# Queries and keys projected in three single-pass products, with weights and tokens split on the chip

## The chip, the cores and the metric

The kernel runs on the 8 cores of one Trainium2 chip. Each core runs the whole first half of the work (attention and gated layer over all 4 batches) and then its own eighth of the rest; no core waits for another. The time is the device time of the slowest core, in microseconds (us). A core has a tensor engine (PE; its weight loads are shown as PEld), a vector engine (DVE), a scalar engine (ACT), GpSimd (POOL) and a queue of SyncE (SP) that issues every transfer of this kernel. The engines run beside each other and are tied by semaphores that the program sets and waits for by hand.

## What is computed

The reference has four residual layers, each `x + layernorm(f(layernorm(x)))`. The change is in the first, causal attention with rotary embedding over 4 batches of 1024 tokens, 16 heads of 64:

```
q = einsum('btd,od->bto', x, wq)   # x (4,1024,128) normalised, wq and wk (1024,128)
k = einsum('btd,od->bto', x, wk)
v = einsum('btd,od->bto', x, wv)
q, k = apply_rotary_emb(q), apply_rotary_emb(k)
probs = softmax(where(causal, q k^T * 64**-0.5, -inf))
out = einsum('bto,do->btd', (probs v), wo)
```

The others are a gated layer of width 384, an attention of 16 heads of 8 channels over 256-token groups, and an attention with a routed layer of 8 experts. All arrays are fp32.

## The kernel before

Heads go in pairs: 8 pairs a batch, `ALL` = 32 pairs in all, each a turn of the loop `for g in range(ALL - 1)` with one body on each engine. The order of the work is written out by hand on each engine; it is software-pipelined: while pair g is weighed, pair g+1 finds its maxima, pair g+2 gets its rotary embedding and pair g+3 is projected.

- **PE, `pair(g)`**: `project(g, j)` makes one of four products (queries or keys, j // 2, and a half of 512 tokens, j % 2) as one fp32 matmul of 128x128 weights with 512 columns, which the profile shows as two instructions. Products 0 and 1 of pair g+3 stand at the turn's end, 2 and 3 of pair g+2 after `weigh` of steps 0 and 1. `max_visit` makes the scores from which maxima are taken, `scores` the ones for the exponentials, `weigh` multiplies probabilities with values, `sum_keys` sums the probabilities, `project_out(b, half)` is the output projection of a batch. Products, visits and sums share two PSUM banks called `ms`, so each of them waits until DVE or ACT has read what was there. `project_out(b, 0)` stands at the end of turn 8(b+1)+1 and the other half one turn later.
- **DVE**: `turn(g, (step, j), ...)` does the rotary embedding: step 0 multiplies a product out of PSUM with cosines and sines, 1 shuffles, 2 adds. `visits` reduces the scores to maxima, `query_low_parts` subtracts the rounded queries from the exact ones, `invert_sums` and `scale_out(g - 1)` divide the previous pair's output by its sums.
- **ACT**: exponentials, and copies out of PSUM: `high_part` (rounded queries and keys), `drain_av`, `drain_sums`, `values`, `minus_maxima`.
- **POOL**: `add_keys` adds probabilities up over key tiles, from `drain_sums` of the turn on, in instructions of 0.3 to 2.4 us one after the other.
- **SP**, per turn, in this order: four sums to rows (`sums_to_rows(g-1)`), the query and key weights of pair g+3 (`load_wqk0`), the inverses to memory and back, spread over 64 rows each, to `inv` (`spread_inverses(g-1)`), the value weights of pair g+2 (`load_wv0`), and the maxima of pair g+1 as two rows of the tile `MR` (`max_rows`). A wait in this queue holds up all that stands behind it. `MR` is the last operand of `scores(g+1, 0, 1)` on PE, the products that the profile calls `ops,ones_row`.

Precision is kept by splitting: a value is written as float32r (the "high part"), the difference to it is the "low part", and scores are three products of high and low parts. `project` alone was left in fp32. The weights went to the tile `w0` and tokens came from `xT`.

Of the kernel before, what the change touches and what calls it, by code (L numbers as in the profile page):

```python
# [26 lines left out]
P = 128  # L27
# [8 lines left out]
SLOTS = PAIRS + 3  # L36
# [102 lines left out]
def block_program(nc, x_in, early, masks, late, rope, wl0, wffn, wmoe, out):  # L139
    with ExitStack() as ctx:  # L140
# [13 lines left out]
        w0 = sb("w0", [P, 3, P])  # L154
# [20 lines left out]
        with ExitStack() as first:  # L175
            ops0 = first.enter_context(nc.sbuf_tensor("ops0", [P, 14, T], F32R))
            p_more = first.enter_context(nc.sbuf_tensor("p_more", [P, 2, 2, T], F32))
        parts = sb("parts", [P, 16, T], F32R)
# [5 lines left out]
        MR = ops0[:, 12, :]  # L184
        head_rows = [slice(0, 64), slice(64, P)]
# [9 lines left out]
        area = sb("area", [P, 13824 + SLOTS * T])  # L195
# [14 lines left out]
        sums = cut(13312, CH)  # L210
# [61 lines left out]
        gates_of = lambda b, f: outT[:, (ALL + f) % SLOTS] if b == 0 else hT[:, f]  # L272
# [9 lines left out]
        loaded, x0_loaded, x_loaded = sem("loaded"), sem("x0_loaded"), sem("x_loaded")  # L282
        wqk0_loaded, wv0_loaded, rows0_loaded = sem("wqk0_loaded"), sem("wv0_loaded"), sem("rows0_loaded")
# [57 lines left out]
        def _(sp):  # L341
            def load_wqk0(g):
                sp.dma_start(w0[:, 0:2].rearrange("p k c -> p (k c)"), wl0[g % PAIRS][:, 0:2 * P]).then_inc(
                    wqk0_loaded, DMAS)

            def load_wv0(g):
                sp.dma_start(w0[:, 2], wl0[g % PAIRS][:, 2 * P:3 * P]).then_inc(wv0_loaded, DMAS)
# [37 lines left out]
            sp.wait_ge(rope_done, 2 * CHUNKS)  # L385
# [4 lines left out]
            sp.wait_ge(rope_done, 2 * 2 * CHUNKS)  # L390
            load_wqk0(2)
            for g in range(ALL):
                if g > 0:
                    sums_to_rows(g - 1)
                if g + 3 < ALL:
                    sp.wait_ge(rope_done, 2 * CHUNKS * (g + 3))
# [31 lines left out]
        def _(pe):  # L428
# [48 lines left out]
            def project(g, j):  # L477

                kind, c = divmod(j, CHUNKS)
                if j == 0:  # L480
                    pe.wait_ge(wqk0_loaded, DMAS * (g + 1))
                    pe.wait_ge(xT_ready, 2 * (batch_of(g) + 1))
                nc.tensor.matmul(take(j % 2), w0[:, kind, :], xT[:, batch_of(g) % 2, c * CH:(c + 1) * CH],  # L483
                                 start=True, stop=True).then_inc(full_dve, 1)

            def values(g):
                pe.wait_ge(wv0_loaded, DMAS * (g + 1))
                for k in range(2):
                    to = take(k, by=(values_ready, 2 * g + k + 1))
                    for i in range(4):  # L490
                        mm = nc.tensor.matmul(to[:, i * P:(i + 1) * P],
                                              xT[:, batch_of(g) % 2, (4 * k + i) * P:(4 * k + i + 1) * P],
                                              w0[:, 2, :], start=True, stop=True)
# [66 lines left out]
            def weigh(g, kt, c):  # L560
# [3 lines left out]
                if kt == 0:  # L564
# [4 lines left out]
                    if c == 0 and g > PAIRS and g % PAIRS in (2, 3):  # L569
                        pe.wait_ge(out_drained, 2 * (batch_of(g) - 1) + g % PAIRS - 1)  # L570
# [20 lines left out]
            def project_out(b, half):  # L591
# [3 lines left out]
                if b < B - 1:  # L595

                    pe.wait_ge(av_free, 2 * (PAIRS * (b + 1) + half + 1) + 1)
                    pe.wait_ge(rows_ready, PAIRS * (b + 1) + half + 3)
# [17 lines left out]
            def pair(g):  # L616
# [34 lines left out]
                if g > PAIRS and g % PAIRS in (1, 2):  # L651
                    project_out(batch_of(g) - 1, g % PAIRS - 1)
# [353 lines left out]
        def _(act):  # L1006
# [4 lines left out]

            def high_part(g, n):
# [78 lines left out]
            def pair(g):  # L1091
                for kt, c in UNITS:
# [3 lines left out]
                    if (kt, c) == (0, 0) and g > PAIRS and g % PAIRS in (2, 3):  # L1096
                        drain_out(batch_of(g) - 1, g % PAIRS - 2)
# [4 lines left out]
                    if (kt, c) == (1, 0) and g > PAIRS and g % PAIRS in (3, 4):  # L1102
                        normalise_out(batch_of(g) - 1, g % PAIRS - 3)
# [16 lines left out]
            drain_x(0)  # L1120
            for n in range(2):
                high_part(0, n)
            high_differences(0)
            values(0)
            minus_maxima(0)
            for n in range(2):
                high_part(1, n)
            high_differences(1)
# [209 lines left out]
        def _(pool):  # L1338
# [75 lines left out]
            for g in range(ALL):  # L1414
                if g > PAIRS and g % PAIRS in (4, 5):
                    add_out(batch_of(g) - 1, g % PAIRS - 4)
# [9 lines left out]
                if g > PAIRS and g % PAIRS in (2, 3):  # L1426
# [75 lines left out]
        def _(dve):  # L1502
# [77 lines left out]

            def query_low_parts(g):
# [71 lines left out]
            dve.wait_ge(consts_done, 3)  # L1653
            turn(0, *TURN_ORDER)
            query_low_parts(0)
            visits(0, *range(len(VISITS)))
            turn(1, *TURN_ORDER)
            query_low_parts(1)
            visits(1, *range(EARLY_VISITS))
            turn(2, (0, 0), (0, 1))  # L1660
            dve.wait_ge(x_loaded, DMAS)
            for g in range(ALL - 1):
                half_out = g > PAIRS and g % PAIRS in (2, 3)
# [18 lines left out]
                if g + 2 < ALL:  # L1682
                    query_low_parts(g + 2)
                if half_out:
                    half = g % PAIRS - 2
# [5 lines left out]
                if half_out:  # L1691
                    if half > 0:
                        dve.wait_ge(normed, 2 * (batch_of(g) - 1) + 1)
                    elif batch_of(g) > 1:
                        dve.wait_ge(xn_ready, batch_of(g))
# [373 lines left out]
```

## Time and profile before

| | |
|---|---|
| median of 3 runs | 1507.15 us (1506.81 to 1531.26) |
| the profiled execution | 1507.26 us |
| its span, slowest core (core 6) | 1505.5 us |
| spans of the 8 cores | 1501.9 to 1505.5 us |
| busy: PE, DVE, POOL, ACT | 89%, 71%, 63%, 48% |

The profiled execution's time is 1.8 us over its span and lies 0.1 us from the median, so that sums made against the trace carry over. The loop over pairs fills some 1000 us of the span, from about 75 to 1080 us. Times of rows below are microseconds from the span's start on core 6.

### The profile page before, as it was taken

The page shows a single profiled execution, that of the slowest core. Times are in us where ns is not written, and L with a number is a line of the kernel's source. Part 1 is how long each engine was busy: PE and PEld are TensorE (multiplying, and loading weights), DVE is VectorE, ACT ScalarE, POOL GpSimd, SP SyncE. Part 2 cuts the span into 40 slices and gives each one's busy share as a digit, 9 for nine tenths or more (in the row PEclk, how much of TensorE's full clock was granted, in tenths as well). Part 3 has the DMA queues.
Part 4 walks back from the last instruction along what each step waited for, and adds up shares of the span by engine and source line. Part 5 has one row for each costly group of instructions (what it writes and reads, how often), then busy time and mean ns, then how long its engine had stood idle before and what let it go on. Part 6 is the DMA issues. An engine that isn't in the chain of part 4 may idle for free. (4 is left out here: it accounts for less than half of the span.)

```text
span 1505.5 us, 27866 instructions; the slowest of 8 cores (1501.9 to 1505.5 us)
## 1 busy us (share of the span) xinstructions
PE 1339.8 (89%) x10568; PEld 789.3 (52%) x10568; DVE 1062.9 (71%) x1779; ACT 721.9 (48%) x1095; POOL 941.1 (63%) x734
## 2 busy tenths in 40 slices
PE   3599999999999999999999999999997569996396
PEld 1255555555665555565555566555475245553164
DVE  4778888888779888778988867985346565662523
ACT  1044545454445554445654444555556456664032
POOL 1168888888779888777988767998543333320000
PEclk9599999999999999999999999999999679997598
DMA  4000110001000001000011000011131000000000
GB/s 114 6 7 21 35 27 21 21 25 37 21 22 21 21 26 36 21 22 21 21 25 37 21 21 22 21 24 46 29 103 55 0 1 2 2 1 2 0 1 8
DMA packets 19973, 36.38 MB, mean 24 GB/s; under 512 B 3904, under 2 KB 13824, under 8 KB 19456
## 3 DMA queue, kind: packets, MB, share of 16 engines
q1 hardware_dynamic: 19840, 34.59, 8.2%
q8 instruction: 85, 1.39, 0.4%
q14 instruction: 48, 0.39, 0.1%
HBM read 33.50 MB, written 0.52 MB: 23 GB/s over the span
## 5 line engine op out<-in xcount | busy, mean ns | idle before, releaser
L1392 POOL TENSOR_TENSOR area<-area 128x640 f32<-128x640 f32 (+5 forms) x256 | 338.8, 1350 | 2.9 <-ACT area L1088 2.7
L1599 DVE TENSOR_REDUCE mxs<-ms 128x2 f32<-128x1024 f32 (+3 forms) x283 | 237.2, 866 | 75.8 <-PE ms L512 70.4
L547 PE MATMUL st<-ops 64*128 64x512 f32 (+3 forms) x2304 | 276.3, 357 | 13.5 <-ACT area L1088 9.8
L1088 ACT ACTIVATE area<-st 128x1024 f32<-128x1024 f32 (+3 forms) x256 | 197.7, 805 | 186.0 <-PE st L547 103.0
L547 PEld LDWEIGHTS st<-ops 64*128 64x128 f32 x2304 | 195.9, 185 | 137.5 <-issue 109.7
L1509 DVE TENSOR_TENSOR extra<-ms,area 128x1024 f32<-128x1024 f32 x128 | 153.8, 1222 | 71.3 <-PE ms L483 70.9
L573 PE MATMUL av<-area 128*64 128x512 f32 (+3 forms) x1024 | 196.9, 498 | 0.0
L1392 POOL TENSOR_TENSOR area<-area,p_more 128x768 f32<-128x768 f32 (+3 forms) x128 | 175.9, 1394 | 1.7 <-ACT p_more L1088 1.6
L1344 POOL TENSOR_TENSOR rstd<-var,neghalf 128x4 f32<-128x4 f32 (+3 forms) x29 | 33.7, 1163 | 197.3 <-DVE var L1526 184.4
L1008 ACT ACTIVATE ops<-area 128x1024 fp32r<-128x1024 f32 x96 | 101.5, 1057 | 107.1 <-DVE area L1509 77.3
L1599 DVE TENSOR_REDUCE mxs<-st 128x2 f32<-128x1024 f32 (+2 forms) x101 | 121.2, 1205 | 39.1 <-PE st L504 22.7
L483 PE MATMUL ms<-xT,w 128*128 128x512 f32 x256 | 141.0, 657 | 3.7 <-ACT xT L1008 1.7
L1088 ACT ACTIVATE p_more<-st 128x1024 f32<-128x1024 f32 (+2 forms) x128 | 98.8, 805 | 86.1 <-PE st L547 47.6
L504 PE MATMUL ms<-ops 64*128 64x512 f32 (+1 forms) x566 | 111.0, 406 | 14.8 <-ACT area L1008 5.8
L1509 DVE TENSOR_TENSOR area<-extra 128x512 f32<-128x512 f32 x128 | 113.8, 892 | 4.2
L1841 DVE TENSOR_REDUCE mxs<-ms 128x1 f32<-128x512 f32 x128 | 85.3, 688 | 43.7 <-PE ms L842 43.4
L1008 ACT ACTIVATE area<-ms 128x512 f32<-128x512 f32 (+1 forms) x99 | 58.9, 596 | 111.3 <-PE ms L587 77.9
L573 PE MATMUL av<-p_more,area 128*64 128x512 f32 (+3 forms) x512 | 100.2, 498 | 0.0
L1464 POOL TENSOR_TENSOR parts<-parts,area 128x512 fp32r<-128x512 f32 x32 | 40.6, 1277 | 89.4 <-ACT area L1227 89.1
L842 PE MATMUL ms<-parts 128*128 128x512 f32 x128 | 64.6, 530 | 33.0 <-POOL parts L1464 15.7
L1563 DVE STREAM_SHUFFLE extra<-extra 128x512 f32<-128x512 f32 x128 | 94.0, 737 | 0.0
L573 PEld LDWEIGHTS av<-area 128*64 128x64 f32 x1024 | 60.6, 136 | 51.1 <-issue 34.9
(202 smaller groups left out, 2353.7 us busy)
## 6 DMA issues: line engine op xcount, KB each, us to landing
area<-inverse SPq DMA_DIRECT2D x64, 256.0 KB, 3.9
area<-wmoe SPq DMA_DIRECT2D x8, 514.0 KB, 13.2
w<-wl SPq DMA_DIRECT2D x32, 128.0 KB, 2.4
w<-wl SPq DMA_DIRECT2D x32, 64.0 KB, 1.9
rows<-area SPq DMA_DIRECT2D x128, 2.0 KB
area<-late SPq DMA_DIRECT2D x1, 1622.5 KB, 9.3
x_all<-x_in SPq DMA_DIRECT2D x1, 1536.0 KB, 15.2
area<-rope SPq DMA_DIRECT2D x1, 1024.0 KB, 11.8
```

Of the source, the lines that this page charges most:

```text
L483: nc.tensor.matmul(take(j % 2), w0[:, kind, :], xT[:, batch_of(g) % 2, c * CH:(c + 1) * CH], start=True, stop=True).then_inc(full_dve, 1)
L504: last[h] = nc.tensor.matmul(to[:, h, off:off + width], QH[u][r, i * P:(i + 1) * P], KH[g % 2][r, c * CH:c * CH + width], start=True, stop ...
L547: last[h] = nc.tensor.matmul(st_pair[c][:, h, a - c * CH:CH], k[r], q[r, a:z], start=(kt == 0 and n == 0), stop=(n == len(products) - 1), ...
L573: mm = nc.tensor.matmul(av[h * C0:(h + 1) * C0, a:z], v0[:, g % 2, kt, h * C0:(h + 1) * C0], p0[(TILES * g + kt) % SPARE][:, h, a:z], star ...
L842: nc.tensor.matmul(next_bank((m_free, 2 * H1 * b + j + 1)), queries1[:, b, n, g, :], keys1[:, b % 2, n, c * CH:(c + 1) * CH], start=True, ...
L1008: return nc.scalar.activation(dst, src, ACT.Copy)
L1088: nc.scalar.activation(p0[(TILES * g + kt) % SPARE][:, :, a:z], st_pair[c][:, :, a - c * CH:CH], ACT.Exp, scale=SCALE0).then_inc(exps, 1)
L1392: done = nc.gpsimd.tensor_tensor(total[:, cols], total[:, cols], this[:, cols], ALU.add)
L1509: return nc.vector.tensor_tensor(dst, a, b, op)
L1563: nc.vector.stream_shuffle(turned[:, j % 2, 1], turned[:, j % 2, 1], SWAP).then_inc(dve_own, own.up())
L1599: last = nc.vector.tensor_reduce(columns[:, c if i >= 4 else 2, :, i], source[:, :, off:off + width], AX.X, ALU.max)
L1841: nc.vector.tensor_reduce(mx[:, c, column:column + 1], source, AX.X, ALU.max).then_inc(m_free, 1)
```

## The change

Queries and keys are projected as three float32r products into the same bank: high weights with high tokens, high weights with low tokens, low weights with high tokens. For this

- ACT copies the raw weights to float32r (`high_weights`, 128x256) and DVE subtracts (`low_weights`, two inputs in SBUF) once per pair; per batch `high_tokens` and `low_tokens` do the same with 128x1024 tokens. `project` waits for both low parts.
- The raw weights of pair g+3 now land in columns 512 to 767 of `inv`, and `sums` lies in its columns 0 to 511. So `load_wqk0(g)` waits for low weights of the pair before and for a `scale_out`, instead of for the rotary embedding, and the spread of inverses, which overwrites `inv`, waits in SP's queue for `low_weights` of this turn. `drain_sums` waits for the `scale_out` before it.
- `outT` has 10 slots instead of 11, and `project_out` with all that follows it comes one turn earlier: at the ends of turns 8(b+1) and 8(b+1)+1.

```diff
-SLOTS = PAIRS + 3
+SLOTS = PAIRS + 2
...
-        w0 = sb("w0", [P, 3, P])
+        w0 = sb("w0", [P, P])
...
+        XH, WH, WL = ops0[:, 13, :], halves[:, 0:2], halves[:, 2:4]
...
-        sums = cut(13312, CH)
+
+        sums, raw_weights = inv[:, 0:CH], inv[:, CH:CH + 2 * P]
...
             def load_wqk0(g):
-                sp.dma_start(w0[:, 0:2].rearrange("p k c -> p (k c)"), wl0[g % PAIRS][:, 0:2 * P]).then_inc(
+                if g > 0:
+                    sp.wait_ge(wl_ready, g)
+                if g > 4:
+                    sp.wait_ge(scaled, g - 4)
+                sp.dma_start(raw_weights, wl0[g % PAIRS][:, 0:2 * P]).then_inc(
                     wqk0_loaded, DMAS)
...
                     sp.wait_ge(scaled, g)
+                sp.wait_ge(wl_ready, min(g + 5, ALL))
                 sp.wait_ge(inv_stored, DMAS * (g + 1))
...
                 if j == 0:
-                    pe.wait_ge(wqk0_loaded, DMAS * (g + 1))
-                    pe.wait_ge(xT_ready, 2 * (batch_of(g) + 1))
-                nc.tensor.matmul(take(j % 2), w0[:, kind, :], xT[:, batch_of(g) % 2, c * CH:(c + 1) * CH],
-                                 start=True, stop=True).then_inc(full_dve, 1)
+                    pe.wait_ge(wl_ready, g + 1)
+                    pe.wait_ge(xl_ready, batch_of(g) + 1)
+                to, cols = take(j % 2), slice(c * CH, (c + 1) * CH)
+                for n, (w, x) in enumerate(((WH, XH), (WH, XL), (WL, XH))):
+                    mm = nc.tensor.matmul(to, w[:, kind, :], x[:, cols], start=(n == 0), stop=(n == 2))
+                mm.then_inc(full_dve, 1)
...
-                if g > PAIRS and g % PAIRS in (1, 2):
-                    project_out(batch_of(g) - 1, g % PAIRS - 1)
+                if g >= PAIRS and g % PAIRS in (0, 1):
+                    project_out(batch_of(g) - 1, g % PAIRS)
...
+            def high_weights(g):
+                act.wait_ge(wqk0_loaded, DMAS * (g + 1))
+                if g > 0:
+                    act.wait_ge(rope_done, 2 * CHUNKS * g)
+                copy(WH.rearrange("p k c -> p (k c)"), raw_weights).then_inc(wh_ready, 1)
...
                 if g > 0:
-                    act.wait_ge(sums_loaded, 4 * DMAS * g)
+                    act.wait_ge(scaled, g)
                 copy(sums, bank[1]).then_inc(sums_ready, 1)
...
+            def high_tokens(b):
+                act.wait_ge(xT_ready, 2 * (b + 1))
+                copy(XH, xT[:, b % 2]).then_inc(xh_ready, 1)
...
                         drain_av(g, 0)
+                    if (kt, c) == (4, 1) and g + 3 < ALL:
+                        high_weights(g + 3)
+                    if (kt, c) == (4, 1) and g % PAIRS == PAIRS - 3 and batch_of(g) + 1 < B:
+                        high_tokens(batch_of(g) + 1)
...
+            def low_weights(g):
+                dve.wait_ge(wh_ready, g + 1)
+                low, high_part = (w.rearrange("p k c -> p (k c)") for w in (WL, WH))
+                tt(low, raw_weights, high_part.bitcast(F32), ALU.subtract).then_inc(wl_ready, 1)
+
+            def low_tokens(b):
+                dve.wait_ge(xh_ready, b + 1)
+                tt(XL[:], xT[:, b % 2], XH.bitcast(F32), ALU.subtract).then_inc(xl_ready, 1)
...
                     query_low_parts(g + 2)
+                if g + 3 < ALL:
+                    low_weights(g + 3)
+                if g % PAIRS == PAIRS - 3 and batch_of(g) + 1 < B:
+                    low_tokens(batch_of(g) + 1)
```

On DVE the new subtraction stands late in each turn, between `query_low_parts` and the second reduction of maxima. Before (`ops<-area,ops` is `query_low_parts`, `mxs` the reductions, `area<-area` is `scale_out`, `extra<-ms,area` the multiplication of the next products):

```order
L1605 TENSOR_REDUCE mxs<-mxs 128x2x4 [waits max_free]
L1599 TENSOR_REDUCE mxs<-st 128x2 [waits max_full1,max_full0,rows_ready]
L1509 TENSOR_TENSOR ops<-area,ops 128x1024 [waits hi_done]
L1599 TENSOR_REDUCE mxs<-st 128x2 [waits max_full1,max_full0]
L1599 TENSOR_REDUCE mxs<-ms 128x2 [waits max_full1,max_full0]
...
L1509 TENSOR_TENSOR area<-area 128x1024 [waits av_free,inv_loaded]
L1509 TENSOR_TENSOR extra<-ms,area 128x1024 [waits rope_done,full_dve] x2
```

Now, at the same place:

```order
L1645 TENSOR_REDUCE mxs<-mxs 128x2x4 [waits max_free]
L1639 TENSOR_REDUCE mxs<-st 128x2 [waits max_full1,max_full0,rows_ready]
L1540 TENSOR_TENSOR ops<-area,ops 128x1024 [waits hi_done]
L1540 TENSOR_TENSOR halves<-area,halves 128x256 [waits wh_ready]
L1639 TENSOR_REDUCE mxs<-st 128x2 [waits max_full1,max_full0]
L1639 TENSOR_REDUCE mxs<-ms 128x2 [waits max_full1,max_full0]
...
L1540 TENSOR_TENSOR area<-area 128x1024 [waits av_free,inv_loaded]
L1540 TENSOR_TENSOR extra<-ms,area 128x1024 [waits rope_done,full_dve] x2
```

One row is new, `halves<-area,halves`, directly behind another subtraction with two inputs in SBUF.

In SP's queue no transfer changes its place, but their waits do. One turn before (`rows<-area` are the sums, `w<-wl` the weights, `ops<-mrows` the maxima):

```order
L364 DMA rows<-area 4x1x128 x3
L343 DMA w<-wl 128x256 [waits rope_done]
L369 DMA inverse<-rows 16x128 [waits inv_ready]
L374 DMA area<-inverse 64x1024 [waits inv_stored,scaled]
L374 DMA area<-inverse 64x1024
L347 DMA w<-wl 128x128 [waits values_ready]
L357 DMA ops<-mrows 1x8x128 [waits rows_ready]
```

Now:

```order
L377 DMA rows<-area 4x1x128 x3
L356 DMA area<-wl 128x256 [waits scaled,wl_ready]
L382 DMA inverse<-rows 16x128 [waits inv_ready]
L388 DMA area<-inverse 64x1024 [waits inv_stored,wl_ready,scaled]
L388 DMA area<-inverse 64x1024
L360 DMA w<-wl 128x128 [waits values_ready]
L370 DMA ops<-mrows 1x8x128 [waits rows_ready]
```

The weights no longer wait for the rotary embedding; the spread of inverses has the wait for `wl_ready` more, and the value weights and the maxima stand behind it.

## Rows read from the trace of the kernel before

**Rows 1.** Stretch of ten turns: us; busy of PE, PEld, DVE, ACT, POOL; granted clock; DMA.

```profile
300.00:600.00 300.00, 293.35 (x2478) 171.23 (x2476) 247.51 (x342) 150.12 (x220) 250.25 (x190) 1.00 0.10 26
```

**Rows 2.** Timeline of PE, one turn: start, duration, instruction [idle before <-releaser].

```profile
603.36 1.98 PE L483 MATMUL ms<-xT,w 128*128 128x512 f32 x4
...
607.02 0.50 PE L504 MATMUL ms<-ops 64*128 64x512 f32 x2 [0.15 <-DVE extra L1509]
...
609.62 1.06 PE L587 MATMUL ms<-area,ones 128*32 128x512 f32 x8
610.61 1.13 PE L483 MATMUL ms<-xT,w 128*128 128x512 f32 x2
611.67 1.33 PE L547 MATMUL st<-ops 64*128 64x512 f32 x12
...
617.95 0.39 PE L504 MATMUL ms<-ops 64*128 64x256 f32 x2
...
633.50 1.98 PE L483 MATMUL ms<-xT,w 128*128 128x512 f32 x4
635.32 7.31 PE L606 MATMUL av<-cst,area 128*128 128x128 f32 x64
```

**Rows 3.** Timeline of DVE, same turn.

```profile
604.52 2.35 DVE L1509 TENSOR_TENSOR extra<-ms,area 128x1024 f32<-128x1024 f32 x2 [1.50 <-PE ms L483]
...
615.18 1.48 DVE L1509 TENSOR_TENSOR area<-extra 128x512 f32<-128x512 f32 x1
616.58 1.22 DVE L1509 TENSOR_TENSOR extra<-ms,area 128x1024 f32<-128x1024 f32 x1
...
620.07 0.68 DVE L1509 TENSOR_TENSOR area<-extra 128x512 f32<-128x512 f32 x1
...
624.71 1.28 DVE L1509 TENSOR_TENSOR ops<-area,ops 128x1024 fp32r<-128x1024 f32 x1
626.78 1.23 DVE L1599 TENSOR_REDUCE mxs<-st 128x2 f32<-128x1024 f32 x1 [0.79 <-PE st L512]
...
631.95 1.22 DVE L1509 TENSOR_TENSOR area<-area 128x1024 f32<-128x1024 f32 x1
```

**Rows 4.** Two instructions of POOL in that turn, its timeline.

```profile
614.03 2.08 POOL L1386 TENSOR_TENSOR area<-area,p_more 128x896 f32<-128x896 f32 x1
...
624.85 2.29 POOL L1392 TENSOR_TENSOR area<-area,p_more 128x512 f32<-128x512 f32 x1
```

**Rows 5.** float32r products of 128 rows in the third layer's stage, timeline, and their reader.

```profile
1255.02 0.70 PE L862 MATMUL st<-parts 128*128 128x512 f32 x2
...
1255.56 0.40 PE L842 MATMUL ms<-parts 128*128 128x512 f32 x1
...
1256.00 0.69 DVE L1841 TENSOR_REDUCE mxs<-ms 128x1 f32<-128x512 f32 x1 [0.97 <-PE ms L842]
```

**Rows 6.** Timeline of SP's queue late in that turn.

```profile
623.42 1.15 SPq L374 DMA_DIRECT2D area<-inverse  x2
...
627.05 1.42 SPq L357 DMA_DIRECT2D ops<-mrows  x2
```

**Rows 7.** The page's transfers from issue to landing: KB each, median us.

```profile
area<-inverse SPq DMA_DIRECT2D x64, 256.0 KB, 3.9
...
inverse<-rows SPq DMA_DIRECT2D x32, 8.0 KB, 1.7
```

**Rows 8.** Timeline of PE around the next turn's first scores.

```profile
629.74 0.47 PE L504 MATMUL ms<-ops 64*128 64x512 f32 x2
630.57 0.96 PE L547 MATMUL st<-ops 64*128 64x512 f32 x6 [0.36 <-ACT p_more L1088]
631.34 0.42 PE L547 MATMUL st<-ops,ones_row 64*128 64x512 f32 x2
```

**Rows 9.** Timeline of ACT late in that turn.

```profile
624.14 0.81 ACT L1088 ACTIVATE area<-st 128x768 f32<-128x768 f32 x1 [0.90 <-PE st L555]
```

**Rows 10.** Timeline of DVE, four token statistics behind `query_low_parts` in a turn that has them.

```profile
218.36 0.86 DVE L1621 BATCH_NORM_STATS2 stats<-x_all 128x6 f32<-128x128 f32 x4
```

More of the change, by code:

```diff
@@ L177, in block_program @@
             p_more = first.enter_context(nc.sbuf_tensor("p_more", [P, 2, 2, T], F32))
+            first.enter_context(nc.sbuf_tensor("area_below_weights", [P, 13312], F32))
+            halves = first.enter_context(nc.sbuf_tensor("halves", [P, 4, P], F32R))
+            first.enter_context(nc.sbuf_tensor("area_below_tokens", [P, SLOTS * T], F32))
+            XL = first.enter_context(nc.sbuf_tensor("tokens_low", [P, T], F32R))
         parts = sb("parts", [P, 16, T], F32R)
@@ L194, in block_program @@
         extra = sb("extra", [P, 4 * CH])
-        area = sb("area", [P, 13824 + SLOTS * T])
+        area = sb("area", [P, 13824 + SLOTS * T + T])
         def cut(a, n):
@@ L492, in values @@
                                               xT[:, batch_of(g) % 2, (4 * k + i) * P:(4 * k + i + 1) * P],
-                                              w0[:, 2, :], start=True, stop=True)
+                                              w0[:], start=True, stop=True)
                     mm.then_inc(full_act, 1)
@@ L568, in weigh @@
                         pe.wait_ge(av_free, 2 * (g - 1) + c + 1)
[L569 to L570 removed]
+                    if c == 0 and g > PAIRS and g % PAIRS in (1, 2):
+                        pe.wait_ge(out_drained, 2 * (batch_of(g) - 1) + g % PAIRS)
                 last = kt == z // P - 1
@@ L595, in project_out @@
                 if b < B - 1:
-                    pe.wait_ge(av_free, 2 * (PAIRS * (b + 1) + half + 1) + 1)
-                    pe.wait_ge(rows_ready, PAIRS * (b + 1) + half + 3)
+                    pe.wait_ge(av_free, 2 * (PAIRS * (b + 1) + half) + 1)
+                    pe.wait_ge(rows_ready, PAIRS * (b + 1) + half + 2)
                     to = half1[0]
@@ L1095, in pair @@
                         drain_av(g - 1, 1)
-                    if (kt, c) == (0, 0) and g > PAIRS and g % PAIRS in (2, 3):
-                        drain_out(batch_of(g) - 1, g % PAIRS - 2)
+                    if (kt, c) == (0, 0) and g > PAIRS and g % PAIRS in (1, 2):
+                        drain_out(batch_of(g) - 1, g % PAIRS - 1)
                     if (kt, c) == (1, 0) and g > 0:
@@ L1120, in _ @@
             drain_x(0)
+            high_tokens(0)
+            high_weights(0)
             for n in range(2):
@@ L1124, in _ @@
             values(0)
+            high_weights(1)
             minus_maxima(0)
@@ L1127, in _ @@
                 high_part(1, n)
+            high_weights(2)
             high_differences(1)
@@ L1414, in _ @@
             for g in range(ALL):
-                if g > PAIRS and g % PAIRS in (4, 5):
-                    add_out(batch_of(g) - 1, g % PAIRS - 4)
+                if g > PAIRS and g % PAIRS in (3, 4):
+                    add_out(batch_of(g) - 1, g % PAIRS - 3)
                 for kt in range(1, TILES):
@@ L1425, in _ @@
                     key_low_parts(g + 2)
-                if g > PAIRS and g % PAIRS in (2, 3):
+                if g > PAIRS and g % PAIRS in (1, 2):
                     roots_and_shifts(4)
@@ L1653, in _ @@
             dve.wait_ge(consts_done, 3)
+            low_tokens(0)
+            low_weights(0)
             turn(0, *TURN_ORDER)
@@ L1656, in _ @@
             visits(0, *range(len(VISITS)))
+            low_weights(1)
             turn(1, *TURN_ORDER)
@@ L1659, in _ @@
             visits(1, *range(EARLY_VISITS))
+            low_weights(2)
             turn(2, (0, 0), (0, 1))
@@ L1662, in _ @@
             for g in range(ALL - 1):
-                half_out = g > PAIRS and g % PAIRS in (2, 3)
+                half_out = g > PAIRS and g % PAIRS in (1, 2)
                 next_tokens = g % PAIRS == PAIRS - 4 and batch_of(g) + 1 < B or g == ALL - 2
```

18 lines of the change are left out of this document (8 added, 10 removed).

## The prediction

> **What bounds the kernel now.** I went from the busy table to the timeline of PE, because PE is busy 89% of the span, and then followed each of its stops in a turn to the engine that ended it. The clock is no part of this: over ten turns the granted share is 1.00, which is 2.4 GHz [rows 1]. A turn without output projection lasts from 603.36 to 633.50, 30.14 us [rows 2], and others like it repeat that to some 0.1 us. PE looks full, but a projection is not only work of PE: it hands a bank to DVE, DVE multiplies it out of PSUM, and only then may the next visit write to `ms`. So I timed these loops.
>
> At the turn's end the product starts at 603.36 [rows 2], DVE starts on it at 604.52 after 1.50 us of idling for PE, and its two multiplications last 2.35 us [rows 3]. The next visit starts at 607.02 and the profile puts 0.15 us of idle time on that multiplication [rows 2]. From the multiplication on DVE is the late one: `sum_keys` at 609.62 waits for a reduction that follows it. So what counts for PE here is the hand-over, 604.52 - 603.36 = 1.16 us after the product's start, and not the product's length.
>
> The same holds for the product at 610.61. The third, one step later, meets another limit. DVE's addition at 615.18 has 128x512 elements and takes 1.48 us, where the next one at 620.07 takes 0.68 [rows 3]. In between lies an instruction of POOL that runs from 614.03 to 616.11 [rows 4]: 0.93 us from 615.18, and 0.55 us are left for the addition itself. The multiplication follows at 616.58 [rows 3], and the visit that needs it starts on PE at 617.95 [rows 2]. POOL's instruction hangs on `drain_sums`, so on `sum_keys`; from 609.62 to 617.95, 8.33 us, the turn runs at the pace of POOL and DVE.
>
> **Part by part.**
>
> The product itself. One fp32 product occupies PE for 611.67 - 610.61 = 1.06 us [rows 2]. Three float32r passes over 128 rows and 512 columns are not in this part of the trace, but the third layer has such passes: two last from 1255.02 to 1255.56, 0.54 us, so three last about 0.81 [rows 5]. PE alone saves 0.25 us a product, or some 0.37 if the first pass pays only a changeover (0.23 for each further one, an estimate); 1.0 to 1.5 us a turn. But the reader of a third pass starts at 1256.00, 0.98 us after the first pass [rows 5], against 1.16 now. So at the turn's end I count 0.18 us. The second product gains as much, and loses it again: its reduction comes earlier, the addition meets the same instruction of POOL, and ends at 616.66 as before. The third gains nothing, since DVE is busy with that addition until 616.58. Bounds: 0 and 1.5 us a turn; I take 0.18. Products end 29 turns; 6 of them will have an output projection behind them, which hides DVE's part. There PE's own time counts: 635.32 - 633.50 = 1.82 us for two products [rows 2], against six passes at 0.23 to 0.27 us, so 0.2 to 0.45, and I take 0.3. Sum: 23 x 0.18 + 6 x 0.3 = 5.9 us gained.
>
> `high_weights` on ACT: 128x256, under a third of the 0.81 us that ACT needs for 128x768, plus a start, some 0.4 us. It falls in the 0.90 us in which ACT waits for PE [rows 9]; without that cover 0.4 us would go to the exponentials.
>
> `low_weights` on DVE. It is an addition of half the width of that at 620.07 (0.68 us), so between 0.28 (half of 0.55) and 0.42 us of its own. It stands right behind `query_low_parts`, which ends at 625.99, and in the trace DVE idles 0.79 us there, until 626.78 [rows 3]. In a plain turn it is therefore hidden, if it starts at once. But an instruction of POOL recorded from 624.85 lasts until 627.13 [rows 4], 2.29 us for 512 columns, because it too had to wait for DVE's subtraction. If POOL goes next, `low_weights` ends at 627.13 + 0.28 = 627.41; if DVE keeps going, at about 626.35. No pair of such subtractions behind one another is in the trace with POOL at work; the nearest row is the addition at 615.18, which waited for POOL to end, so I take 627.41. The Trainium skill's page "SBUF — State Buffer" (section "Who interferes with whom") says that a DVE instruction with two SBUF inputs and a GpSimd instruction that reads SBUF exclude each other for a whole instruction, and that issue order decides who blocks. By that rule POOL's, issued earlier, would go first, which speaks against this change, and the row of 1.48 us agrees with its first half; the sum would be 1520 us by that and 1504 without.
>
> What 627.41 costs. In a plain turn the reductions run until about 628.6 and 629.8, and the visit at 629.74 slips by some 0.2 us, inside the 0.36 us in which PE waits anyway for ACT [rows 8]. In 9 turns (three with statistics of the next tokens, six with those of the output projection) four statistics of 0.86 us together [rows 10] stand in between: 628.27, reductions until 629.5 and 630.7, then the visit with its 0.47 us [rows 8] until 631.3 with the semaphores. The scores at 630.57 slip by 0.7 us: 6.3 us in all. In 3 turns `low_tokens` stands there too, 1.28 us as `query_low_parts` [rows 3] and up to 1 us more for POOL: the scores slip by 1.1 to 2.1, I take 1.6: 4.8 us.
>
> SP's queue. `load_wqk0` itself moves to a place where it waits for nothing late. But the spread of inverses, at 623.42 before, now waits for `low_weights` and so starts at 627.45, and its second half at about 628.0. Behind it stand the value weights (0.4 us, not needed before the next turn) and `max_rows`: 1.15 us of spread [rows 6] and 0.4 make 629.05, and the second row's issue, half of 1.42 us later [rows 6], 629.76. An 8 KB transfer takes 1.7 us [rows 7], so the rows, which are smaller, land about 631.46; behind the second spread (628.0 + 3.9 [rows 7]) it would be 631.9. PE needs them at 631.34 [rows 8]. So 0.1 to 0.6 us of new waiting, and I take 0.3 us in the 16 of 28 turns where PE is not already late by the above: 4.8 us. `scale_out` needs the spread at 631.95 [rows 3] and gets it by 631.9; were it later, its 1.22 us have until 634.48, when the next product arrives, a cover of 1.3 us. `drain_sums` follows `sum_keys`, due at 639.76, and so waits for a `scale_out` that ended 6 us before.
>
> The output projection, a turn earlier, waits for `scale_out`, which ends at 633.17 while PE arrives at 635.32 less 0.3: nothing. The start is longer by `high_tokens`, `low_tokens` and `low_weights` one after the other, 1.1 (an estimate from 0.81 us for 768 columns [rows 9]) + 1.28 + 0.3 us, less 0.18: 2.5 us. After the loop nothing changes.
>
> Sum on the profiled execution's 1507.3 us: - 5.9 + 6.3 + 4.8 + 4.8 + 2.5 = + 12.5, so **1520 us**. The profiled execution lies 0.1 us from the median of the runs shown.
>
> **Rivals.**
>
> DVE keeps the way after `query_low_parts`. Then `low_weights` is done at 626.35, the rows land a microsecond earlier and none of the three costs arises: 1507.3 - 5.9 + 2.5 = 1504. For it: DVE starts its next instruction before the last has ended, as at 616.58. Against: the addition at 615.18.
>
> PE's saving arrives whole. If the hand-over to DVE were as much shorter as PE's time and POOL's instructions came earlier as well, 29 turns would give 1.15 us each (between 1.0 and 1.5): 1507.3 - 33 + 2.5 = 1476. Against it stands the wait for DVE at 607.02 and the 1.48 us.
>
> Slower by more than 2%: SP's queue becomes the bound. The rows of `max_rows` are in time only if `low_weights` ends by about 627.2; from there each microsecond on DVE is one of PE, in all 28 turns. If a second instruction of POOL, about 1 us, gets in ahead, the time is 1520 + 28 = 1548. For it: the queue keeps its order, and `low_weights` stands among POOL's busiest stretch. Against: at 615.18 DVE waited for one instruction only.
>
> **How the numbers follow.** Forecast (1508 to 1533 with its bounds) 0.52; DVE keeps the way (1499 to 1508) 0.24; whole saving 0.06; queue as the bound 0.13; the rest, 0.05, lies between these. The range 1500 to 1536 leaves out the whole saving, most of the slow rival and a little at the bottom. Two per cent, 30 us, is about what a measurement of this kernel can tell from no change. Faster by over 2% (under 1477): 0.05; slower by over 2% (over 1537): 0.13; within: 0.82.
>
> **What would show it.** Turns of 30.2 to 30.4 us, not 29; the addition ahead of the third multiplication still near 1.5 us; `halves<-area,halves` on DVE lasting over 1 us from its start, and ending with an instruction of POOL; the spread issued 4 us later than now; a wait of PE at the `ops,ones_row` products. Turns of 29 us would show the loops through DVE wrong; turns of over 31 us, the order at the port or in SP's queue. A third pass that takes PE longer than 0.27 us would make the first term wrong.

## The result and the profile after

The changed kernel takes 1575.35 us, the median of four runs (1572.62 to 1577.29), beside 1507.14 us for the kernel before on the same chip: 1.0448 times as long, with a 95% interval of 1.0433 to 1.0463. The forecast was 1520 us and no change that can be told. The profiled execution took 1577.29 us, with a span of 1575.5 us on its slowest core and 1551.3 us on its fastest. Where a ratio below does not fit the time beside it, disturbed runs are in the median and not in the ratio. Stages ahead of the 32 pairs and behind them kept their length to some 2 us; the loss lies in the loop over pairs, which lasted 1012.7 us from the first scores of pair 1 to those of pair 31 on the slowest core, and 941.9 before.

What answers to [rows 8] is PE's timeline at the beginning of a turn.

```profile
543.96 0.50 PE L560 MATMUL st<-ops,ones_row 64*128 64x512 f32 x2
...
574.20 0.96 PE L560 MATMUL st<-ops 64*128 64x512 f32 x6 [0.25 <-ACT p_more L1111]
576.40 0.69 PE L560 MATMUL st<-ops,ones_row 64*128 64x512 f32 x2 [1.24 <-DMA ops<-mrows]
576.89 1.49 PE L560 MATMUL st<-ops 64*128 64x512 f32 x6
```

A turn now lasts 576.40 - 543.96 = 32.44 us. The product with `ones_row`, which followed the other scores without a wait, waits 1.24 us for the transfer of `mrows`. Right behind it six passes of scores last 1.49 us; the same six took 0.96 us two lines higher. The next view of the same kernel, windows with the busy time of PE, PEld, DVE, ACT and POOL, the granted clock, the DMA share and GB/s, says why.

```profile
300.00:600.00 300.00, 274.49 (x2312) 166.21 (x2314) 252.56 (x331) 145.89 (x214) 229.30 (x174) 0.98 0.09 23
...
573.00:577.00 4.00, 2.51 (x24) 1.66 (x22) 3.77 (x4) 1.44 (x2) 4.00 (x5) 0.94 0.45 102
577.00:579.00 2.00, 2.00 (x16) 1.15 (x14) 0.59 (x1) 1.02 (x1) 2.00 (x3) 0.50 0.00 0
579.00:581.00 2.00, 2.00 (x11) 1.33 (x12) 0.00 (x0) 1.62 (x2) 1.63 (x1) 0.76 0.00 0
```

In the 4 us in which PE was busy 2.51 us the clock began to fall; then it stood at 0.50, which is 1.2 GHz, and came back behind 579. Over 300 to 600 us the first line answers to [rows 1]: PE is busy 274 us instead of 293, though it lost some of its clock. Where the wait came from shows in SP's queue and on DVE ahead of it, in the same turn; first SP, answering to [rows 6], with the page's transfers below (KB each, median us to landing).

```profile
571.10 1.14 SPq L388 DMA_DIRECT2D area<-inverse  x2
...
572.29 0.56 SPq L360 DMA_DIRECT2D w<-wl  x1
...
572.89 1.41 SPq L370 DMA_DIRECT2D ops<-mrows  x2
```

```profile
area<-inverse SPq DMA_DIRECT2D x64, 256.0 KB, 4.0
...
w<-wl SPq DMA_DIRECT2D x32, 64.0 KB, 3.8
```

The spread of inverses is issued at 571.10, and value weights and rows follow it within 3.2 us. The value weights take 3.8 us to land, which took 1.9 us before. The second of the two row transfers is issued half of 1.41 us after 572.89, at 573.60, and its data are there 2.8 us later. That is no single case: by the semaphore events in the traces, over the turns that have a spread ahead of the rows, the second row lands 2.8 us after its issue in the median on this core, and 1.8 us in the kernel before. The DMA engines were 97% busy from 573 to 574 us, while the rows were under way, and 20% from 627 to 628 us at the same place of the turn before. DVE and POOL, answering to [rows 3] and [rows 4], show why the spread is so late.

```profile
567.26 3.49 POOL L1423 TENSOR_TENSOR area<-area,p_more 128x512 f32<-128x512 f32 x2
...
568.33 1.28 DVE L1540 TENSOR_TENSOR ops<-area,ops 128x1024 fp32r<-128x1024 f32 x1
...
569.54 1.50 DVE L1540 TENSOR_TENSOR halves<-area,halves 128x256 fp32r<-128x256 f32 x1
...
591.72 1.66 DVE L1540 TENSOR_TENSOR area<-extra 128x512 f32<-128x512 f32 x1
...
593.30 1.21 DVE L1540 TENSOR_TENSOR extra<-ms,area 128x1024 f32<-128x1024 f32 x1
```

POOL's instruction ends at 570.75. `low_weights` lasts 1.50 us and ends at 571.04, 0.29 us behind that and 2.71 us after the start of `query_low_parts`; six hundredths later SP issues the spread. The waits of this kind in the whole loop, from the view of waits between 100 and 1100 us (engine, tile and line, waited for: us in total, times, longest), on the slowest core, core 3, and then on the fastest, core 2:

```profile
PE st L560 <- DMA ops<-mrows: 32.5, 23, 2.2
```

```profile
PE st L560 <- DMA ops<-mrows: 20.0, 24, 1.6
```

So nearly every turn waits, by 0.8 to 1.4 us on the mean. Core 3's loop is 23.8 us longer than core 2's; its rows land 2.8 us after their issue in the median and core 2's 2.4 us, it waits some 13 us more, and in the records of the granted clock it stands at half for 44 us against 17.

### The profile page after: what moved, and what is told of

It is laid out like the page before. It is cut to its first block and busy times, and to the rows that moved or that the text cites. A ratio compares the mean times of both kernels' runs of the same rounds, so it can differ in the third digit from the quotient of the medians.

```text
span 1575.5 us, 28253 instructions; the slowest of 8 cores (1551.3 to 1575.5 us)
## 1 busy us (share of the span) xinstructions
PE 1346.4 (85%) x10696; PEld 820.1 (52%) x10696; DVE 1141.3 (72%) x1815; ACT 742.4 (47%) x1131; POOL 943.0 (60%) x734
## 3 DMA queue, kind: packets, MB, share of 16 engines
q8 instruction: 86, 1.41, 0.4%
## 5 line engine op out<-in xcount | busy, mean ns | idle before, releaser
L1423 POOL TENSOR_TENSOR area<-area 128x640 f32<-128x640 f32 (+5 forms) x256 | 335.2, 1335 | 2.7 <-ACT area L1111 2.5
L560 PE MATMUL st<-ops 64*128 64x512 f32 (+3 forms) x2304 | 283.9, 365 | 7.7 <-ACT area L1111 5.7
L586 PE MATMUL av<-area 128*64 128x512 f32 (+3 forms) x1024 | 201.3, 508 | 0.0
L1423 POOL TENSOR_TENSOR area<-area,p_more 128x768 f32<-128x768 f32 (+3 forms) x128 | 172.3, 1365 | 1.7 <-ACT p_more L1111 1.6
L1375 POOL TENSOR_TENSOR rstd<-var,neghalf 128x4 f32<-128x4 f32 (+3 forms) x29 | 42.4, 1461 | 194.9 <-DVE var L1557 181.2
L1540 DVE TENSOR_TENSOR area<-extra 128x512 f32<-128x512 f32 x128 | 118.2, 926 | 4.5 <-DVE extra L1594 0.5
L496 PE MATMUL ms<-ops,halves 128*128 128x512 f32 x256 | 109.6, 450 | 6.5 <-DVE halves L1540 6.2
L1416 POOL COPY area<-area 128x128 f32<-128x128 f32 x42 | 12.7, 302 | 162.7 <-ACT area L1021 150.7
```

What stands on the lines that cost most here:

```text
L496: mm = nc.tensor.matmul(to, w[:, kind, :], x[:, cols], start=(n == 0), stop=(n == 2))
L560: last[h] = nc.tensor.matmul(st_pair[c][:, h, a - c * CH:CH], k[r], q[r, a:z], start=(kt == 0 and n == 0), stop=(n == len(products) - 1), ...
L586: mm = nc.tensor.matmul(av[h * C0:(h + 1) * C0, a:z], v0[:, g % 2, kt, h * C0:(h + 1) * C0], p0[(TILES * g + kt) % SPARE][:, h, a:z], star ...
L1423: done = nc.gpsimd.tensor_tensor(total[:, cols], total[:, cols], this[:, cols], ALU.add)
L1540: return nc.vector.tensor_tensor(dst, a, b, op)
```

## The experiments

The theories. **Queue:** the rows of the maxima are late because the spread, held up by `low_weights`, stands ahead of them in SP's queue. **DVE:** the three new subtractions and what they push aside cost more than the sum had. **Product:** the three passes themselves cost time.

**One fp32 product in the changed kernel.** Everything else stays; it leaves out the low parts.

```diff
-                for n, (w, x) in enumerate(((WH, XH), (WH, XL), (WL, XH))):
-                    mm = nc.tensor.matmul(to, w[:, kind, :], x[:, cols], start=(n == 0), stop=(n == 2))
-                mm.then_inc(full_dve, 1)
+                nc.tensor.matmul(to, WH[:, kind, :].bitcast(F32), XH[:, cols].bitcast(F32),
+                                 start=True, stop=True).then_inc(full_dve, 1)
```

> The changed kernel with one fp32 product of the high parts alone (the low parts are made and left out of the product). Queue theory: the wait for the rows stays, and the time too: 1570 to 1590 us. Rival (float32r products bring the loss, by clock or hand-over): 1505 to 1525 us.

Measured: 1577.09 us, 1.0448 (1.0411 to 1.0485). The whole loss is there without the three passes.

**The product alone.** Three passes, with parts that are split once at the start; `high_weights` and `low_weights` of later pairs and `high_tokens` and `low_tokens` of later batches are left out, so every pair multiplies by the first pair's parts. Raw weights have a tile of their own, and the spread waits as before.

```diff
-                if g + 3 < ALL:
-                    low_weights(g + 3)
-                if g % PAIRS == PAIRS - 3 and batch_of(g) + 1 < B:
-                    low_tokens(batch_of(g) + 1)
```

> Three float32r passes from high and low parts that are made once, for the first pair and batch, and used for all (so the output is another one); no split per pair or batch, weights in their own tile, the spread as before. If the hand-over to DVE is what counts, as predicted, 0.18 us a turn: about 1503 us (1498 to 1507). If PE's own time counts, 1.0 to 1.5 us a turn: 1465 to 1480 us.

Measured: 1503.18 us, 0.9955 (0.994 to 0.997). Turns as PE's timeline has them, the first `ones_row` product of two:

```profile
536.67 0.44 PE L563 MATMUL st<-ops,ones_row 64*128 64x512 f32 x2
...
566.67 0.44 PE L563 MATMUL st<-ops,ones_row 64*128 64x512 f32 x2
```

30.00 us against 30.14 in [rows 2], and 36.43 where an output projection follows, against 36.73. The product gains 0.14 and 0.3 us, as the loops through DVE said, and not the microsecond that PE saves.

**The late spread alone.** The kernel before, with one wait in SP's queue for a reduction on DVE that comes where `low_weights` ends in the changed kernel or a little later.

```diff
                 if g > 0:
                     sp.wait_ge(scaled, g)
+                if g + 3 < ALL:
+                    sp.wait_ge(max_free, len(VISITS) * (g + 2) + 2)
                 sp.wait_ge(inv_stored, DMAS * (g + 1))
```

> The kernel before, with one wait more in SP's queue: the spread of inverses waits for the reduction of visit 1 of the turn, which ends some 0.6 us later in a turn than the low weights do in the changed kernel. Queue theory: PE waits some 1.5 to 2 us at the ops,ones_row products in 28 turns, and its clock is halved for stretches after some of them: 1550 to 1595 us, though nothing is split and products are fp32. Rival: 1507 to 1515 us.

Measured: 1608.0 us, 1.0656 (1.0631 to 1.068), even above what was expected. One turn, SP and PE, and the windows behind it:

```profile
583.63 1.13 SPq L376 DMA_DIRECT2D area<-inverse  x2
...
584.80 0.56 SPq L347 DMA_DIRECT2D w<-wl  x1
...
585.41 1.40 SPq L357 DMA_DIRECT2D ops<-mrows  x2
...
589.12 0.50 PE L549 MATMUL st<-ops,ones_row 64*128 64x512 f32 x2 [2.03 <-DMA ops<-mrows]
```

```profile
591.00:593.00 2.00, 2.00 (x11) 1.24 (x10) 0.00 (x0) 1.46 (x2) 1.41 (x1) 0.50 0.00 0
```

No product, no subtraction and no load is changed here, and the kernel is 99 us slower. The wait at the rows is 2.03 us, and the clock falls to half behind it.

**A spread that is less late.** The same wait, but for `query_low_parts`, about 1.4 us ahead of the end of `low_weights`.

```diff
+                if g + 3 < ALL:
+                    sp.wait_ge(qlo_done, g + 4)
```

> The kernel before with one added wait: the spread of inverses waits for query_low_parts (about 1.4 us earlier than the end of low_weights in the changed kernel, 1.0 us later than the spread before). Nothing else differs from the kernel before. Queue theory with a threshold: the rows are issued about 0.6 to 1.0 us later than before and land just in time, turns of 30.15 to 30.4, 1507 to 1516. Rival, any spread close to the rows makes them late, whatever the order of times: 1540 or more, with waits over 1 us at the first scores and stretches of half clock.

Measured: 1.0067 (1.0043 to 1.0092), 1517.66 us at the lowest, some 2 us above the range of the theory and far under the rival's. One turn, SP and PE:

```profile
540.00 1.13 SPq L376 DMA_DIRECT2D area<-inverse  x2
...
541.79 1.40 SPq L357 DMA_DIRECT2D ops<-mrows  x2
545.72 0.49 PE L549 MATMUL st<-ops,ones_row 64*128 64x512 f32 x2 [0.22 <-DMA ops<-mrows]
```

The rows are there 3.2 us after their second issue, and PE waits 0.22 us. Plain turns are 30.2 to 30.7 us, and no stretch of the loop is at half clock. So the loss by the queue begins about here: the rows need some 3 us, not 1.7, when a spread is under way.

**Another order in SP's queue.** The changed kernel, with store of the inverses, value weights, rows, and then the spread.

```diff
                 if g > 0:
-                    spread_inverses(g - 1)
+                    store_inverses(g - 1)
                 if g + 2 < ALL:
                     sp.wait_ge(values_ready, 2 * (g + 2))
                     load_wv0(g + 2)
                 if g + 1 < ALL:
                     max_rows(g + 1)
+                if g > 0:
+                    spread_inverses(g - 1)
```

> The changed kernel with another order in SP's queue: store of the inverses, value weights, rows of the maxima, and only then the spread of inverses. Everything on DVE stays. Queue theory: the rows no longer stand behind the wait for low_weights, so the first scores of a turn wait no more; the spread starts about 1.2 us later still, lands some 1.7 us after the start of those scores and makes scale_out wait up to 1 us, inside its cover of 1.3 us. The loss that DVE's subtractions themselves bring stays, as in the run with own weights (1540): 1530 to 1552. Rival, the loss comes from the shared tile or from the transfers' number and not from the order: 1565 or more. Rival, the late spread costs as much as the late rows: 1555 to 1580.

Measured: 1.0253 (1.0228 to 1.0278), 1546.31 us at the lowest. One turn, SP, PE and DVE:

```profile
561.63 1.37 SPq L370 DMA_DIRECT2D ops<-mrows  x2
...
563.12 1.15 SPq L390 DMA_DIRECT2D area<-inverse  x2
...
565.93 0.44 PE L565 MATMUL st<-ops,ones_row 64*128 64x512 f32 x2
...
567.93 1.50 DVE L1545 TENSOR_TENSOR area<-area 128x1024 f32<-128x1024 f32 x1 [1.30 <-DMA area<-inverse]
```

PE waits no more at the rows, and `scale_out` waits 1.30 us instead, which most turns hide; in two plain turns, of 33.9 and 34.1 us, `scale_out` met POOL's instruction by it. The order in the queue was the cause, not the shared tile as such.

**Raw weights in a tile of their own.** This takes away the reason for the new wait of the spread.

```diff
-        sums, raw_weights = inv[:, 0:CH], inv[:, CH:CH + 2 * P]
+        raw_weights = sb("raw_weights", [P, 2 * P])[:]
+        sums = inv[:, 0:CH]
-                if g > 4:
-                    sp.wait_ge(scaled, g - 4)
-                sp.wait_ge(wl_ready, min(g + 5, ALL))
```

> The changed kernel with the raw weights in a tile of their own, so that the spread of inverses waits for no low weights. Queue theory (the loss is the wait of PE for the two rows of maxima, which stand behind the late spread in SP's queue, and the half-clock stretches after it): no wait at the ops,ones_row products, granted clock 1.00 from 300 to 1080 us, and only the costs of the two subtractions on DVE left, 1508 to 1525 us. Rival (the loss is DVE's: the subtractions blocked by POOL delay the reductions and what follows): over 1550 us.

Measured: 1540.07 us, 1.0208 (1.0184 to 1.0232): over half of the loss is gone, but the kernel is still 15 us above the upper end that the queue theory gave. Plain turns are 30.00 us. The rest stands in six turns and those behind them. First one with `low_tokens`, from its beginning near 224 us: DVE, POOL and PE:

```profile
226.07 2.43 DVE L1670 TENSOR_SCALAR mv<-mv 128x8 f32<-128x8 f32 x1
226.07 2.39 POOL L1404 TENSOR_TENSOR ops<-area,ops 128x1024 fp32r<-128x1024 f32 x1
...
232.03 0.49 PE L515 MATMUL ms<-ops 64*128 64x512 f32 x2 [2.62 <-DVE extra L1538]
...
253.98 1.23 DVE L1538 TENSOR_TENSOR halves<-raw_weights,halves 128x256 fp32r<-128x256 f32 x1
...
255.13 2.02 DVE L1538 TENSOR_TENSOR tokens_low<-xT,ops 128x1024 fp32r<-128x1024 f32 x1
...
257.07 1.22 DVE L1637 TENSOR_REDUCE mxs<-st 128x2 f32<-128x1024 f32 x1
...
258.34 0.50 PE L515 MATMUL st<-ops 64*128 64x512 f32 x2 [1.52 <-DVE mxs L1637]
...
261.51 2.35 POOL L1404 TENSOR_TENSOR ops<-area,ops 128x1024 fp32r<-128x1024 f32 x1
261.60 3.35 DVE L1538 TENSOR_TENSOR area<-area 128x1024 f32<-128x1024 f32 x1
```

The larger loss is at the beginning. `low_weights` ahead of the token statistics has made DVE late, and its last instruction on the moments (`mv<-mv`) now starts together with POOL's `key_low_parts` and lasts 2.43 us; it took 0.47 us in the kernel before. `scale_out` and the multiplication of the next product stand behind it, and PE waits 2.62 us for the latter. At the end of the turn the first of the four reductions comes after both subtractions, and PE waits 1.52 us for it. `scale_out` then starts a tenth of a microsecond after the next `key_low_parts` (2.35 us) and lasts 3.35 us instead of 1.22 [rows 3], but here PE waits only 0.32 us for the multiplication behind it. In three turns with statistics of the output projection it is `scale_out` that does the harm:

```profile
427.70 3.49 DVE L1538 TENSOR_TENSOR area<-area 128x1024 f32<-128x1024 f32 x1
427.73 2.38 POOL L1404 TENSOR_TENSOR ops<-area,ops 128x1024 fp32r<-128x1024 f32 x1
...
431.12 2.34 DVE L1538 TENSOR_TENSOR extra<-ms,area 128x1024 f32<-128x1024 f32 x2
...
433.60 0.50 PE L515 MATMUL ms<-ops 64*128 64x512 f32 x2 [2.54 <-DVE extra L1538]
```

```profile
434.00:437.60 3.60, 3.60 (x18) 0.85 (x20) 3.27 (x6) 0.00 (x0) 0.00 (x0) 0.56 0.00 0
```

The product is there, its multiplication stands behind `scale_out`, PE waits 2.54 us, and the clock falls once more. Such a turn is 33.70 us, one with `low_tokens` 36.8. The clock falls behind each of the nine stops of PE of 1.5 to 2.6 us in these six turns.

**Without `low_tokens`.** The run with own weights, less the three subtractions for later batches; their low parts are those of the first batch.

```diff
-                if g % PAIRS == PAIRS - 3 and batch_of(g) + 1 < B:
-                    low_tokens(batch_of(g) + 1)
```

> The run with own weights, less the subtraction of low_tokens for the second to fourth batch (three instructions on DVE in the whole program; the low part of the tokens of the first batch is used in all of them). If these three make the turns of 36.8 us, they fall to 30.5 to 32 and the turn after each to 30.1, some 17 us less than 1540: 1520 to 1527. If low_weights alone is enough to make them late, since the statistics of the tokens stand behind it: 1534 to 1541.

Measured: 1530.36 us, 1.0167 (1.0112 to 1.0221). Between the two expectations: the three turns fall from 36.8 to 35.0, not to 32, and the turn behind each from some 31.2 to 30.0. `low_tokens` costs 9 to 10 us; `low_weights` alone, ahead of the statistics of the turn before, makes these turns 3.7 us longer: the moments still last 2.43 us in all three, and PE still waits 2.6 us behind them.

**DVE's work in another order.** The whole change with own weights: `low_weights` behind the reduction of visit 2, `low_tokens` in halves, `scale_out` ahead of the moments.

```diff
-                visits(g + 2, 1, 2, 3, 4)
+                visits(g + 2, 1, 2)
+                if g + 3 < ALL:
+                    low_weights(g + 3)
+                visits(g + 2, 3)
+                if new_tokens:
+                    low_tokens(batch_of(g) + 1, 0)
+                visits(g + 2, 4)
+                if g > 0:
+                    scale_out(g - 1)
...
-                if g > 0:
-                    scale_out(g - 1)
-                turn(g + 3, (0, 0), (0, 1))
+                turn(g + 3, (0, 0))
+                if new_tokens:
+                    low_tokens(batch_of(g) + 1, 1)
+                turn(g + 3, (0, 1))
```

> The whole change with own weights tile, and DVE's work in another order: low_weights behind the reduction of the third visit of the four, low_tokens in two halves (one ahead of the last reduction, one between the two multiplications of the next product), scale_out ahead of the moments. Theory (late reductions, and scale_out blocked by POOL's instruction, then a fall of the clock): turns of 30.0, token turns 31.3 to 32, turns with an output projection 36.4, 1503 to 1513. Rival, the subtraction costs its time wherever it stands, since it meets POOL's instructions at each place: 1525 to 1545.

Measured: 1.0095 (1.0068 to 1.0121), 1521.21 us at the lowest. Most turns went where the theory put them (30.0, 31.25, 36.43); three took 30.5, and the turn behind each `low_tokens` took 35.1 to 35.8. The beginning of the first of these, DVE, POOL and PE:

```profile
257.47 2.36 POOL L1405 TENSOR_TENSOR ops<-area,ops 128x1024 fp32r<-128x1024 f32 x1
257.83 3.08 DVE L1539 TENSOR_TENSOR area<-area 128x1024 f32<-128x1024 f32 x1
260.83 1.21 DVE L1539 TENSOR_TENSOR extra<-ms,area 128x1024 f32<-128x1024 f32 x1
261.97 0.68 DVE L1539 TENSOR_TENSOR tokens_low<-xT,ops 128x512 fp32r<-128x512 f32 x1
...
262.70 0.79 PE L495 MATMUL ms<-ops,halves 128*128 128x512 f32 x1 [3.50 <-DVE tokens_low L1539]
```

**And `scale_out` further back.** In those three turns it stands behind both multiplications, and the pass with low tokens is the last.

```diff
+                if new_tokens:
+                    scale_out(g - 1)
...
-                for n, (w, x) in enumerate(((WH, XH), (WH, XL), (WL, XH))):
+                for n, (w, x) in enumerate(((WH, XH), (WL, XH), (WH, XL))):
+                    if n == 2:
+                        pe.wait_ge(xl_ready, 2 * batch_of(g) + 1 + c)
```

> The run with the moved parts, with two more moves for the three turns of new tokens: scale_out behind both multiplications of the next product there, and the pass with the low tokens as the last of the three. In the run before, the three turns after those took 35.1 to 35.8 us, since scale_out was blocked for 3.08 us ahead of a multiplication. If that was the whole of what remained, they fall to some 31.5: 1506 to 1514. Rival, the instruction of POOL blocks low_tokens instead and the product waits as long: 1518 to 1524.

Measured: 1513.46 us, 1.0035 (1.0022 to 1.0048). The three turns are 32.93 us, and no stretch of the loop is at half clock. So the whole change can be had some 5 us above the kernel before; what is left is above all 2.9 us in each of three turns. None of these runs points to a whole version that beats it.

**The third product's hand-over.** The multiplication of the fourth quarter goes ahead of the addition that POOL blocks at 615.18 [rows 3], in the last kernel and in the kernel before.

```diff
-                turn(g + 2, (2, 2), (0, 3), (1, 3))
+                turn(g + 2, (0, 3), (2, 2), (1, 3))
```

> The same with the multiplication of the fourth quarter of the rotation ahead of the addition of the third, which POOL blocks. If the addition's 1.5 us are what the third product's reader waits for, the hand-over is up to 0.4 us shorter in 28 turns: 1496 to 1508. Rival, the addition meets the next instruction of POOL and what follows it comes later by as much: no change against the run beside it, or some us slower.

> The kernel before with only that exchange of two instructions on DVE, its fp32 product kept. The same theory with the longer product: up to 0.2 us a turn, 1501 to 1507. Rival: no change or slower, 1507 to 1515.

Measured: 1.0653 (1.0633 to 1.0673) and 1.0304 (1.029 to 1.0319). Both far off, slower. DVE and POOL of the kernel before with the exchange:

```profile
311.48 0.72 DVE L1509 TENSOR_TENSOR area<-extra 128x512 f32<-128x512 f32 x1
...
313.84 3.51 POOL L1392 TENSOR_TENSOR area<-area,p_more 128x640 f32<-128x640 f32 x2
313.95 2.00 DVE L1509 TENSOR_TENSOR area<-extra 128x512 f32<-128x512 f32 x1
...
319.53 2.09 DVE L1509 TENSOR_TENSOR ops<-area,ops 128x1024 fp32r<-128x1024 f32 x1
```

The addition that was blocked is free (0.72 us), and the next one, a tenth of a microsecond behind POOL's, lasts 2.00 us where it took 0.68 [rows 3]; `query_low_parts` lasts 2.09 instead of 1.28. Plain turns are 31.3 us. My rival for this run was right in kind and too small.

## Why the prediction was wrong

**The product, right.** 5.9 us of gain were counted; alone it gained 0.45% of 1509.23 us, 6.8. The addition ahead of the third multiplication still takes 1.66 us, as foretold, and PE's saving did not arrive.

**The order at the port, right.** The end of `low_weights` was put at 2.70 us behind the start of `query_low_parts`, since POOL's instruction would go first; it is 2.71 here, and within 0.01 us of that in 24 of 29 turns on core 3. The rule of the Trainium skill's page "SBUF — State Buffer" (section "Who interferes with whom"), that a DVE instruction with two SBUF inputs and a GpSimd instruction that reads SBUF exclude each other for a whole instruction, agrees with the 1.50 us here and with the 3.35 and 3.49 us of `scale_out`. The order of the recorded starts does not always tell who is blocked: at 427.70 DVE started 0.03 us ahead of POOL and was held up all the same.

**SP's queue, the step that failed.** "An 8 KB transfer takes 1.7 us", and so "I take 0.3 us in the 16 of 28 turns", 4.8 us. The issues came as forecast: the spread 2.77 us after the start of `query_low_parts` (I had 2.74), the second row transfer 5.27 after it (5.05). But the 1.7 us were measured on another transfer, with nothing large ahead of it. For the rows themselves that was nearly right in the kernel before, 1.8 us. Close behind a spread they took 2.8 us, 3.2 in the turn shown of the run with the milder wait, and the value weights 3.8 instead of 1.9. So the wait is 1.24 us in the turn shown, 1.4 us on the mean of 23 turns on core 3, and it comes in nearly all turns. The slower rival, "SP's queue becomes the bound", had the place and not the price: it was to need a second instruction of POOL, which did not come. With own weights 1.0448 falls to 1.0208: this step, with the clock that is lost behind it, is worth some 36 us.

**The clock, missing.** "The clock is no part of this" held for the kernel before only. On core 3 all 13 stretches at half clock between 100 and 1100 us begin at the end of a stop of PE of 1.2 to 2.2 us or within 2.4 us of it; but there are 23 such stops, so not each one has a stretch behind it. The sum priced a wait as its own length. How much of the 68 us is the clock was not measured by itself. On core 3 it is at most 22 us, half of the 44 us at half clock; cores 2 and 3 of one execution differ by 23.8 us with 13 us more waiting, which leaves about 11 us for 27 us more of half clock.

**DVE's turns, too small.** 6.3 us for nine turns with statistics and 4.8 for three with `low_tokens`. With own weights the kernel is still 31 us slower, though the product gains 6.8. The delays themselves were near: `low_tokens` took 2.02 us, as its 1.28 and up to 1 more. I stopped at the first late scores and did not follow the slip to the moments and to `scale_out`, which it pushes onto POOL's `key_low_parts`: 2.4 us instead of 0.5, or 3.5 instead of 1.2, ahead of a multiplication that PE then waits for, by 2.5 to 2.6 us. That costs 3.7 us in each of six turns, some 22 us with the clock behind it. The run in another order, where only that and the places of the subtractions differ, gives 17 us back, and the next one some 9 more.

**What stays open.** The value weights alone do not delay the rows: they stand directly ahead of them in the run with own weights too, where the spread is over, and there the rows land after 1.8 us. Whether a late spread would do it without them was not tried. The rows of the changed kernel land after 2.76 to 2.85 us in the median on cores 1, 3, 5 and 7 and after 2.39 to 2.55 us on the others, and no run shows why. That a stop brings the clock down is seen where a stretch of half clock stands behind one; why others have none stays open, and no run changed the clock alone.

## What to carry to other kernels

A wait added to a queue has to be priced by all that stands behind it, with landing times of a transfer that follows a large one, not of one that goes alone. Where two engines block each other for whole instructions, follow a slip of half a microsecond on through the turn: what counts is which instruction it meets next, and an exchange that frees one instruction can block two others. A stop of a busy PE may cost more than its length, so the granted clock belongs into the sum.

## What had not been expected of the hardware

The granted clock, 1.00 in ten turns of the kernel before [rows 1], fell to 0.50 behind 13 of 23 stops of PE of 1.2 to 2.2 us on core 3 of the changed kernel, and came back by itself; six passes of scores then took 1.49 us instead of 0.96. In the run with the milder wait, whose stops at the rows were 0.6 us at most on the slowest core, it did not fall in the loop. And a 64 KB load of value weights landed after 3.8 us behind a spread of two times 256 KB, against 1.9 where the spread was issued earlier; the rows of 4 KB behind them after 2.8 us against 1.8. An instruction on 128x8 elements of DVE took 2.43 us instead of 0.47 beside one of POOL.
